# Three reorderings in a two-layer graph-attention kernel: one low part on VectorE and ScalarE, one mask product on GpSimd, two weight loads on the DMA queue

## The chip, the cores and the metric

The kernel runs on one core of a Trainium2 chip. The metric is the device time of one execution in microseconds (us). The core has TensorE (PE, matrix products), VectorE (DVE), ScalarE (ACT), GpSimd (POOL) and SyncE (SP), which here issues every DMA. The engines run their own instruction lists in order and meet at semaphores only.

## The reference

Per batch element (128 of them, 64 rows of 768 numbers) two layers of graph attention are computed on normalised rows. Cut to what matters:

```
h = max(layernorm(x), 0)
for l in range(2):
    u_left  = (h @ (h @ W_left[l].T).T)  / sqrt(768)     # 64 x 64 scores
    u_right = (h @ (h @ W_right[l].T).T) / sqrt(768)
    u = u_left on and above the diagonal of adj, u_right below it
    e = exp(u) * adj
    attention = e / (e.sum(axis=2) + 1e-10)
    ctx = attention @ (h @ W_lin[l].T + b_lin[l])
    h = relu(layernorm_ddof1(ctx) * ln_a[l] + ln_b[l])
out = x + h
```

## The kernel before

**Units.** Eight batch elements (512 rows) make a unit; 16 units of layer 0 (0 to 15) are followed by 16 of layer 1 (16 to 31). Layer 0 writes its rows to a tensor `h1` in DRAM, and layer 1 reads them back.

**Precision.** Every fp32 operand is split into two fp16 halves, a high and a low one: high = the rounded number, low = what is left. A product is three fp16 products (high by high, high by low, low by high). So each result that is used again takes two steps: ACT writes its high part (`m_high`, `v_high`, `h_hi`) and then DVE, or POOL for the rows, writes its low part (`m_low`, `v_low`, `h_lo`).

**Products.** Except in unit 0, a matrix product of 2 x 2 blocks is done with seven block products in Strassen's manner, here numbered 1 to 7; their sums are made on DVE and ACT (`t1`, `u2`, `u4`, `c11`, `c22`, `c21`, with `v_` ahead for v) in three slots of a tile `stage`. A unit has three jobs for the scores (`m_p1` to `m_p7`) and two for v, the rows times the third weights (`v_p1` to `v_p7`, job j = 0 and 1). v has eight blocks, named (j, 11), (j, 12), (j, 21), (j, 22). Each block's low part counts up one semaphore, `v_lo_done`, so the order in which the blocks are finished is fixed by a table, `V_ORDER`.

The order of the instructions on each engine is written out by hand, in one function `unit` per engine. At the end of a unit PE does `v_p6(1)`, `v_p7(1)`, `v_p5(1)`, then the next unit's `m_p1(0)`, `v_p3(1)`, and so on. `v_p6` and `v_p5` of one job write the same PSUM bank, so DVE moves the result of the first away (`v_u2`, "the move of the second half's sum") before the second may start:

```
def v_p5(n, par, j):
    pe.wait_ge(s_vu2, 2 * fast_before(n) + j + 1)
    v_passes(n, par, j, 5)
```

On DVE the end of a unit is L1250 `v_c21(0)`, two low parts L1257 `v_low(1,11)` and `v_low(0,21)`, then L1214 `v_u2(1)`. Each `v_low` waits for ACT's high part of the same block (L869).

**Rows of the next unit.** While a unit is computed, the rows of the next one are prepared in pieces A11, A12, A21, A22 and sums S1 to S4: ACT writes the high part of a piece into one of three slots of `ring` (L804), POOL the low part (L657), and SP sends the pair through a DMA transpose into `hop`. A slot is free again when the transpose of three pieces earlier has landed.

**Context.** The attention product of unit n - 1 is done during unit n, in four parts `context(n - 1, i)`, i = 0 to 3. Each is read out by DVE's `c_stats` and `c_center` (L1355, which writes one of two slots of `z`) before the next may overwrite its PSUM banks; `c_center(2)` also waits until the store of part 0 (`h_rows<-z`) has landed, since it writes the same slot. POOL's `c_pow` (L681) stands between `c_stats` and `c_affine`.

**Change of layers.** The weights of layer 1 lie split in DRAM (`next_m`, `next_v`). SP loads them in units 15 and 16 with `load_weights(job)`: jobs 0 to 2 into `w_hi` and `w_lo` (1344 KB each), job 3, that of v, into `wv_hi` and `wv_lo` (2016 KB each). All DMAs of SP run through one queue. In unit 16 (`begins` is true) SP issues, in this order: rows, mask, adjacency, bias, both halves of v's weights, the four transposes of A11 to A22, the stores of the context rows. POOL begins each unit but the first with `tri_mask` (L685), which waits for the mask's DMA.

## Time and profile before

| | |
|---|---|
| median of 3 runs | 2328.35 us (2328.33 to 2331.72) |
| the profiled execution | 2327.21 us, its span 2325.5 us |
| PE busy | 2275.5 us, 98% of the span |
| DVE, ACT, POOL busy | 77%, 40%, 40% |
| mean granted clock of PE | 0.997 |
| chain that ended last | PE 85%, DVE 8%, issue 3%, ACT 2% |

PE's busy time is modelled: a matrix instruction is shown at its full length in the pipe, and the next one starts before its end. So idle time in the views begins only after the modelled end, and a shorter pause is seen by comparing the starts of two instructions. A wait is put down to the engine whose semaphore came last.

### The profile page before, as it was taken

The page shows a single profiled execution, that of the slowest core. Times are in us where ns is not written, and L with a number is a line of the kernel's source. Part 1 is how long each engine was busy: PE and PEld are TensorE (multiplying, and loading weights), DVE is VectorE, ACT ScalarE, POOL GpSimd, SP SyncE. Part 2 cuts the span into 40 slices and gives each one's busy share as a digit, 9 for nine tenths or more (in the row PEclk, how much of TensorE's full clock was granted, in tenths as well). Part 3 has the DMA queues.
Part 4 walks back from the last instruction along what each step waited for, and adds up shares of the span by engine and source line. Part 5 has one row for each costly group of instructions (what it writes and reads, how often), then busy time and mean ns, then how long its engine had stood idle before and what let it go on. Part 6 is the DMA issues. An engine that isn't in the chain of part 4 may idle for free.

```text
span 2325.5 us, 53682 instructions
## 1 busy us (share of the span) xinstructions
PE 2275.5 (98%) x21674; PEld 1809.0 (78%) x21674; DVE 1789.0 (77%) x3373; ACT 928.3 (40%) x1754; POOL 931.9 (40%) x983
## 2 busy tenths in 40 slices
PE   7899999999999999999999999999999999999998
PEld 6678777788777887777877778877778877778875
DVE  8877888778788888887667677787677777777777
ACT  6344343443443443443433434334333333343332
POOL 3344443444434534434434344344344343343420
PEclk9999999999999999999999999999999999999999
DMA  7334544454445445445585455544554545445531
GB/s 224 82 86 118 116 118 113 112 119 127 102 113 133 102 123 127 108 110 130 160 257 122 104 120 120 130 119 110 117 123 117 130 106 112 131 110 127 128 98 62
DMA packets 493352, 282.91 MB, mean 122 GB/s; under 512 B 413744, under 2 KB 442288, under 8 KB 492080
## 3 DMA queue, kind: packets, MB, share of 16 engines
q1 hardware_dynamic: 493104, 279.48, 48.3%
q8 instruction: 171, 2.80, 0.5%
q14 instruction: 77, 0.63, 0.1%
HBM read 117.57 MB, written 62.72 MB: 78 GB/s over the span
## 4 chain that ended last, share of the span: by engine, by line
PE 85%; DVE 8%; issue 3%; ACT 2%; DMA 1%; POOL 1%; DVEq 0%; ACTq 0%; SPq 0%
PE ps_a L1652 10%; PE ps_a L1648 10%; PE ps_a L1650 10%; PE ps_b L1652 5%; PE ps_b L1648 5%; PE ps_b L1650 5%; PE ps_a L1662 4%; PE ps_a L1666 4%; PE ps_a L1664 4%; PE ps_d L1652 2%; PE ps_d L1648 2%; PE ps_d L1650 2%; PE ps_s L1865 2%; PE ps_b L1664 2%; PE ps_b L1662 2%
## 5 line engine op out<-in xcount | busy, mean ns | idle before, releaser
L657 POOL TENSOR_TENSOR ring<-xr,ring 128x384 f16<-128x384 f32 x496 | 498.4, 1020 | 709.0 <-ACT ring L804 709.0
L1648 PE MATMUL ps_a<-hop,w_hi 128*128 128x256 f16 x2232 | 608.5, 273 | 0.0
L1652 PE MATMUL ps_a<-hop,w_lo 128*128 128x256 f16 x2232 | 608.4, 273 | 0.0
L1650 PE MATMUL ps_a<-hop,w_hi 128*128 128x256 f16 x2232 | 608.4, 273 | 0.0
L1194 DVE TENSOR_TENSOR m_lo<-stage,m_hi 128x512 f16<-128x512 f32 x279 | 216.1, 775 | 141.4 <-ACT m_hi L852 141.4
L852 ACT ACTIVATE m_hi<-stage 128x512 f16<-128x512 f32 x279 | 174.9, 627 | 374.1 <-DVE stage L1182 217.2
L1648 PE MATMUL ps_b<-hop,w_hi 128*128 128x256 f16 x1116 | 304.2, 273 | 1.1 <-DVE stage L1176 1.1
L1652 PE MATMUL ps_b<-hop,w_lo 128*128 128x256 f16 x1116 | 304.2, 273 | 0.0
L1650 PE MATMUL ps_b<-hop,w_hi 128*128 128x256 f16 x1116 | 304.2, 273 | 0.0
L804 ACT ACTIVATE ring<-xr 128x384 f16<-128x384 f32 x496 | 250.7, 512 | 84.1 <-DMA hop<-ring 68.9
L1648 PEld LDWEIGHTS ps_a<-hop,w_hi 128*128 128x128 f16 x2232 | 218.5, 98 | 36.1
L1650 PEld LDWEIGHTS ps_a<-hop,w_hi 128*128 128x128 f16 x2232 | 218.5, 98 | 36.0
L1662 PE MATMUL ps_a<-wv_hi,hop 128*128 128x384 f16 x720 | 235.0, 326 | 5.8 <-DVE stage L1214 5.0
L1652 PEld LDWEIGHTS ps_a<-hop,w_lo 128*128 128x128 f16 x2232 | 218.4, 98 | 25.4
L1664 PE MATMUL ps_a<-wv_lo,hop 128*128 128x384 f16 x720 | 234.7, 326 | 0.0
L1666 PE MATMUL ps_a<-wv_hi,hop 128*128 128x384 f16 x720 | 234.7, 326 | 0.0
L685 POOL TENSOR_TENSOR mask<-mask,tri 128x512 f32<-128x512 f32 x32 | 40.8, 1276 | 379.7 <-DMA mask<-adj_rows 379.7
L1324 DVE BATCH_NORM_STATS2 c_bn<-ps_c 128x6 f32<-128x384 f32 x252 | 128.7, 552 | 43.3 <-PE ps_c L1884 42.5
L1865 PE MATMUL ps_s<-hop,m_hi 128*128 128x64 f16 x1536 | 146.9, 194 | 11.9 <-DVE m_lo L1188 8.5
L1368 DVE SCALAR_TENSOR_TENSOR z<-z,c_scale,b_bc 128x768 f32<-128x768 f32 x126 | 142.1, 1128 | 14.4 <-DVE c_scale L1365 0.5
L1865 PEld LDWEIGHTS ps_s<-hop,m_hi 128*128 128x128 f16 x1536 | 137.3, 99 | 19.0 <-DVE m_lo L1188 9.0
L1652 PE MATMUL ps_d<-hop,w_lo 128*128 128x256 f16 x558 | 152.1, 273 | 0.0
(345 smaller groups left out, 5304.4 us busy)
## 6 DMA issues: line engine op xcount, KB each, us to landing
h_rows<-z SPq DMA_DIRECT2D x64, 384.0 KB, 3.0
xr<-h_rows SPq DMA_DIRECT2D x64, 384.0 KB, 3.8
xr<-x_rows SPq DMA_DIRECT2D x62, 384.0 KB, 3.9
res<-x_rows SPq DMA_DIRECT2D x62, 384.0 KB, 4.0
out<-z SPq DMA_DIRECT2D x62, 384.0 KB, 2.9
mask<-adj_rows SPq DMA_DIRECT2D x32, 256.0 KB, 2.7
hop<-ring SPq DMA_TRANSPOSE x496, 2.8
next_m<-res SPq DMA_DIRECT2D x54, 128.0 KB, 2.1
```

The lines of the kernel that those rows point to most:

```text
L657: nc.gpsimd.tensor_tensor(to[:, 1, :], piece_at(pair_rows(r), i), to[:, 0, :], ALU.subtract).then_inc(s_lo, 1)
L804: nc.scalar.activation(piece_ring(r, i)[:, 0, :], piece_at(pair_rows(r), i), ACT.Copy).then_inc(s_hi, 1)
L852: nc.scalar.activation(m_at(m_hi, c), m_part(stage[:, slot_of(c), :]), ACT.Copy).then_inc(s_m_hi, 1)
L1194: nc.vector.tensor_tensor(m_at(m_lo, c), m_part(stage[:, slot_of(c), :]), m_at(m_hi, c), ALU.subtract).then_inc(s_m_lo, 1)
L1368: nc.vector.scalar_tensor_tensor(rows_of(n, i), rows_of(n, i), c_scale[:, i:i + 1], b_bc[:], ALU.mult, ALU.add).then_inc(s_z2, 1)
L1648: nc.tensor.matmul(to, w_hi[:, i, w, k, at], h[:, k, :], start=(fresh and oo == 0 and k == 0), stop=False, skip_group_check=True)
L1650: nc.tensor.matmul(to, w_hi[:, i, w, k, at], h[:, HK + k, :], start=False, stop=False, skip_group_check=True)
L1652: ins = nc.tensor.matmul(to, w_lo[:, i, w, k, at], h[:, k, :], start=False, stop=(k == HK - 1), skip_group_check=True)
L1662: nc.tensor.matmul(to, h[:, k, at], wv_hi[:, w, k, :], start=(fresh and k == 0), stop=False, skip_group_check=True)
L1664: nc.tensor.matmul(to, h[:, k, at], wv_lo[:, w, k, :], start=False, stop=False, skip_group_check=True)
L1666: ins = nc.tensor.matmul(to, h[:, HK + k, at], wv_hi[:, w, k, :], start=False, stop=(k == HK - 1), skip_group_check=True)
L1865: nc.tensor.matmul(to, hi, h[:, o % HK, at], start=(o == 0 and blk == 0 and q == 0), stop=False, skip_group_check=True)
```

## The change

Three things are moved; no instruction is added or dropped, and nothing else is computed.

1. In units 1 to 30 the block (0, 21) of v goes ahead of (1, 11) in `V_ORDER`. On DVE `v_low(0,21)` and `v_u2(1)` go ahead of `v_low(1,11)`, on ACT `v_high(0,21)` ahead of `v_high(1,11)`.
2. In unit 16 POOL does `tri_mask` behind the low parts of A11 to A22 instead of first.
3. The load of the weights of job 2 goes from the end of unit 15 behind the first rows of unit 16; of v's weights the low half goes behind the four transposes A11 to A22.

DVE at the end of unit 2, before; `v_lo` are the low parts, L1250 is `v_c21(0)`, L1214 `v_u2(1)`, L1105 a low part of the next layer's weights:

```order
L1257 TENSOR_TENSOR v_lo<-mask,v_hi 128x384 [waits v_hi_done]
L1250 SCALAR_TENSOR_TENSOR stage<-ps_b,stage 128x384 [waits v_u2_read,p4_done]
L1257 TENSOR_TENSOR v_lo<-stage,v_hi 128x384 [waits v_hi_done] x2
L1214 SCALAR_TENSOR_TENSOR stage<-ps_a,blin_bc 128x384 [waits p6_done,v_lo_done]
L1105 SCALAR_TENSOR_TENSOR res<-res 128x512 [waits part_hi_done]
```

And the same place now, where these lines are L1261, L1268, L1225 and L1116:

```order
L1268 TENSOR_TENSOR v_lo<-mask,v_hi 128x384 [waits v_hi_done]
L1261 SCALAR_TENSOR_TENSOR stage<-ps_b,stage 128x384 [waits v_u2_read,p4_done]
L1268 TENSOR_TENSOR v_lo<-stage,v_hi 128x384 [waits v_hi_done]
L1225 SCALAR_TENSOR_TENSOR stage<-ps_a,blin_bc 128x384 [waits p6_done,v_lo_done]
L1268 TENSOR_TENSOR v_lo<-stage,v_hi 128x384 [waits v_hi_done]
L1116 SCALAR_TENSOR_TENSOR res<-res 128x512 [waits part_hi_done]
```

One low part stands between `v_c21(0)` and `v_u2(1)` instead of two; the other one follows the move.

SP from the end of unit 15 into unit 16, before (L478 the rows, L461 and L464 the weights, L489 transposes, L525 the stores of context rows):

```order
L461 DMA w_hi<-next_m 128x5376 [waits p4_done,part_kept]
L461 DMA w_lo<-next_m 128x5376
L478 DMA xr<-h_rows 128x768 [waits h_lo_done,rows_stored1,rows_stored0]
L478 DMA xr<-h_rows 128x768
L502 DMA mask<-adj_rows 128x512 [waits v_lo_done]
L504 DMA adj_e<-adj_pairs 128x256 [waits att_done]
L557 DMA blin_bc<-b_lin 128x768 [waits v_c12_done]
L464 DMA wv_hi<-next_v 128x8064 [waits p4_done,part_kept]
L464 DMA wv_lo<-next_v 128x8064
L489 DMA_TRANSPOSE hop<-ring 128x6x128 [waits p4_done,h_lo_done]
L489 DMA_TRANSPOSE hop<-ring 128x6x128 [waits h_lo_done] x3
L525 DMA h_rows<-z 128x768 [waits z_affine_done] x2
```

And now:

```order
L484 DMA xr<-h_rows 128x768 [waits h_lo_done,rows_stored1,rows_stored0]
L484 DMA xr<-h_rows 128x768
L462 DMA w_hi<-next_m 128x5376 [waits p4_done,part_kept]
L462 DMA w_lo<-next_m 128x5376
L508 DMA mask<-adj_rows 128x512 [waits v_lo_done]
L510 DMA adj_e<-adj_pairs 128x256 [waits att_done]
L565 DMA blin_bc<-b_lin 128x768 [waits v_c12_done]
L465 DMA wv_hi<-next_v 128x8064 [waits p4_done,part_kept]
L495 DMA_TRANSPOSE hop<-ring 128x6x128 [waits p4_done,h_lo_done]
L495 DMA_TRANSPOSE hop<-ring 128x6x128 [waits h_lo_done] x3
L470 DMA wv_lo<-next_v 128x8064
L531 DMA h_rows<-z 128x768 [waits z_affine_done] x2
```

The low half of v's weights has moved from ahead of the four transposes to between them and the stores; the other weights from ahead of the rows to behind them.

The diff, cut to its core:

```diff
@@ -351,13 +351,15 @@
             return r + 2 * t if r < 2 else 2 * r + t
 
 
-        V_ORDER = ((0, 11), (0, 22), (0, 12), (1, 11), (0, 21), (1, 22), (1, 12), (1, 21))
-
+        V_ORDER = ((0, 11), (0, 22), (0, 12), (0, 21), (1, 11), (1, 22), (1, 12), (1, 21))
+
+        FIRST_V_ORDER = ((0, 11), (0, 22), (0, 12), (1, 11), (0, 21), (1, 22), (1, 12), (1, 21))
         LAST_V_ORDER = tuple((j, c) for j in range(2) for c in (11, 12, 21, 22))
         M_ORDER = (11, 22, 12, 21)
 
         def v_count(n, j, c):
-            return 8 * n + (LAST_V_ORDER if n == UNITS - 1 else V_ORDER).index((j, c)) + 1
+            order = FIRST_V_ORDER if n == 0 else LAST_V_ORDER if n == UNITS - 1 else V_ORDER
+            return 8 * n + order.index((j, c)) + 1
 
         def m_count(job, c):
             return 4 * job + M_ORDER.index(c) + 1
@@ -456,13 +458,17 @@
                 parts = JOB_PARTS * (job + 1) if job < 3 else PARTS
                 sp.wait_ge(s_part_out, 128 * parts)
                 sp.wait_ge(s_p[4], 5 * (NGROUP - 1) + (job + 1 if job < 3 else 5))
-                for s, home in enumerate((w_hi, w_lo) if job < 3 else (wv_hi, wv_lo)):
-                    if job < 3:
-                        sp.dma_start(home[:, job].rearrange("p w k c -> p (w k c)"),
-                                     next_m[job, s].rearrange("p w f -> p (w f)")).then_inc(s_home[job], 16)
-                    else:
-                        sp.dma_start(home[:].rearrange("p w k c -> p (w k c)"),
-                                     next_v[s].rearrange("p w f -> p (w f)")).then_inc(s_home[job], 16)
+                for s, home in enumerate((w_hi, w_lo) if job < 3 else ()):
+                    sp.dma_start(home[:, job].rearrange("p w k c -> p (w k c)"),
+                                 next_m[job, s].rearrange("p w f -> p (w f)")).then_inc(s_home[job], 16)
+                if job == 3:
+                    sp.dma_start(wv_hi[:].rearrange("p w k c -> p (w k c)"),
+                                 next_v[0].rearrange("p w f -> p (w f)")).then_inc(s_home[job], 16)
+
+
+            def load_low_weights():
+                sp.dma_start(wv_lo[:].rearrange("p w k c -> p (w k c)"),
+                             next_v[1].rearrange("p w f -> p (w f)")).then_inc(s_home[3], 16)
 
             def load_rows(n, layer, j):
                 r = 2 * (n + 1) + j
@@ -534,6 +540,8 @@
                 if has_next(n):
                     place["buf"] = 1 - par
                     load_rows(n, nl, 0)
+                if begins:
+                    load_weights(2)
                 if has_part(n):
                     load_part(n)
                 if first:
@@ -567,6 +575,8 @@
                     place["pair"] = 0
                     for i in (A11, A12, A21, A22):
                         transpose(n, r, i)
+                if begins:
+                    load_low_weights()
                 if has_part(n):
                     keep_part(n, 0)
                 if has_before(n):
@@ -613,8 +623,6 @@
                         transpose(n, r + 1, i)
                 if has_part(n):
                     keep_part(n, 3)
-                if ends:
-                    load_weights(2)
 
             for t in range(2):
                 sp.dma_start(xr[:, t, :], x[2 * t * P:(2 * t + 1) * P, :]).then_inc(s_x_in[t], 16)
@@ -689,8 +697,9 @@
                 before, nl, r = has_before(n), next_layer(n, layer), 2 * (n + 1)
                 prep = has_next(n)
                 sums = prep and not is_plain(n + 1)
+                begins = is_unit(n, NGROUP)
                 place["pair"] = 0
-                if not is_plain(n):
+                if not is_plain(n) and not begins:
                     tri_mask(n)
                 if prep and nl == 0:
                     x_pow(r, 0)
@@ -705,6 +714,8 @@
                 if prep:
                     h_lo(r, A21)
                     h_lo(r, A22)
+                if begins:
+                    tri_mask(n)
                 if sums:
                     for i in (S1, S3, S2, S4):
                         h_sum(r, i)
@@ -1056,10 +1067,10 @@
                 if sums:
                     h_hi(r + 1, S3)
                 v_high(n, 0, 12)
-                v_high(n, 1, 11)
                 if sums:
                     h_hi(r + 1, S1)
                 v_high(n, 0, 21)
+                v_high(n, 1, 11)
                 if sums:
                     h_hi(r + 1, S4)
                 if has_part(n):
@@ -1563,9 +1574,9 @@
                 v_c11(n, 1)
                 v_low(n, 0, 12)
                 v_c21(n, par, 0)
-                v_low(n, 1, 11)
                 v_low(n, 0, 21)
                 v_u2(n, par, 1)
+                v_low(n, 1, 11)
                 if has_part(n):
                     part_lo(n, 3)
 
```

## Rows read from the trace of the kernel before

**Rows 1.** Waits of PE: engine, line, awaited; total us, times, longest us

```profile
PE ps_a L1662 <- DVE stage L1214: 5.0, 9, 0.9
```

**Rows 2.** Timeline of PE at `v_p5(1)`: start, us, engine, line, operation, [idle <-releaser]

```profile
247.52 0.33 PE L1666 MATMUL ps_b<-wv_hi,hop 128*128 128x384 f16 x1
247.99 0.34 PE L1662 MATMUL ps_a<-wv_hi,hop 128*128 128x384 f16 x1
...
319.32 0.34 PE L1662 MATMUL ps_a<-wv_hi,hop 128*128 128x384 f16 x1 [0.89 <-DVE stage L1214]
...
1809.05 0.34 PE L1662 MATMUL ps_a<-wv_hi,hop 128*128 128x384 f16 x1 [0.44 <-DVE stage L1214]
```

**Rows 3.** Timeline of DVE at the end of units 2 and 3

```profile
245.60 1.74 DVE L1257 TENSOR_TENSOR v_lo<-stage,v_hi 128x384 f16<-128x384 f32 x2
...
315.24 0.56 DVE L1257 TENSOR_TENSOR v_lo<-mask,v_hi 128x384 f16<-128x384 f32 x1
...
316.18 2.49 DVE L1257 TENSOR_TENSOR v_lo<-stage,v_hi 128x384 f16<-128x384 f32 x2
318.71 0.56 DVE L1214 SCALAR_TENSOR_TENSOR stage<-ps_a,blin_bc 128x384 f32<-128x384 f32 x1
```

**Rows 4.** Timeline of ACT at the same place of unit 3

```profile
315.15 0.52 ACT L869 ACTIVATE v_hi<-stage 128x384 f16<-128x384 f32 x1
315.58 0.51 ACT L804 ACTIVATE ring<-xr 128x384 f16<-128x384 f32 x1
316.30 0.52 ACT L869 ACTIVATE v_hi<-stage 128x384 f16<-128x384 f32 x1 [0.22 <-DVE stage L1250]
```

**Rows 5.** Timeline of POOL at the same place of unit 3

```profile
316.16 0.91 POOL L657 TENSOR_TENSOR ring<-xr,ring 128x384 f16<-128x384 f32 x1 [1.67 <-ACT ring L804]
317.31 0.95 POOL L657 TENSOR_TENSOR ring<-xr,ring 128x384 f16<-128x384 f32 x1 [0.24 <-ACT ring L804]
```

**Rows 6.** Timeline of PE in unit 16

```profile
1193.72 0.34 PE L1882 MATMUL ps_c<-v_hi,att_hi 128*128 128x384 f16 x1 [1.04 <-DVE z L1355]
...
1201.71 0.24 PE L1865 MATMUL ps_s<-hop,m_hi 128*128 128x64 f16 x1 [2.91 <-DVE m_lo L1194]
...
1204.27 0.34 PE L1648 MATMUL ps_a<-hop,w_hi 128*128 128x256 f16 x1
...
1208.26 0.33 PE L1882 MATMUL ps_c<-v_hi,att_hi 128*128 128x384 f16 x1
```

**Rows 7.** Windows, PE alone: stretch, us, busy (count), granted clock, DMA share, GB/s

```profile
1202.00:1204.00 2.00, 2.00 (x42) 0.50 0.74 177
```

**Rows 8.** Timeline of POOL in unit 16, the mask product

```profile
1186.56 1.27 POOL L685 TENSOR_TENSOR mask<-mask,tri 128x512 f32<-128x512 f32 x1 [15.46 <-DMA mask<-adj_rows]
```

**Rows 9.** Timeline of DVE in unit 16

```profile
1188.37 0.15 DVE L1362 TENSOR_SCALAR c_den<-c_sd 128x1 f32<-128x1 f32 x1 [3.04 <-POOL c_sd L681]
...
1192.65 1.02 DVE L1355 SCALAR_TENSOR_TENSOR z<-ps_c,c_mv,a_bc 128x768 f32<-128x768 f32 x1
...
1205.63 1.02 DVE L1355 SCALAR_TENSOR_TENSOR z<-ps_c,c_mv,a_bc 128x768 f32<-128x768 f32 x1 [2.79 <-DMA h_rows<-z]
```

**Rows 10.** Timeline of ACT in unit 16, the high part of A22

```profile
1199.60 0.52 ACT L804 ACTIVATE ring<-xr 128x384 f16<-128x384 f32 x1 [9.80 <-DMA hop<-ring]
```

**Rows 11.** Timeline of SP's DMA issues in unit 16

```profile
1180.76 0.45 SPq L464 DMA_DIRECT2D wv_lo<-next_v  x1
1189.32 13.09 SPq L489 DMA_TRANSPOSE hop<-ring  x4
1202.46 1.05 SPq L525 DMA_DIRECT2D h_rows<-z  x2
```

**Rows 12.** DMA issues, 1156 to 1206 us: count, KB each, us to landing

```profile
w_hi<-next_m SPq DMA_DIRECT2D x2, 1344.0 KB, 6.8
...
wv_hi<-next_v SPq DMA_DIRECT2D x1, 2016.0 KB, 13.7
wv_lo<-next_v SPq DMA_DIRECT2D x1, 2016.0 KB, 18.1
```

## The prediction

> **What bounds the kernel now.** I read the page first: the tensor engine (PE) is busy for 98% of the span, so time is won or lost only where PE stands still. Then the list of waits for PE: its one entry that comes back all through the kernel is L1662 waiting for VectorE's (DVE's) L1214 [rows 1]. Then the timeline of PE at these places [rows 2], and of the engines that feed them [rows 3 to 5]; last the stretch from 1175 to 1210 us, where unit 16, the first of layer 1, begins [rows 6 to 12].
>
> The recurring wait is that of the last product of a unit, `v_p5(1)`, for `v_u2(1)` (L1214), which empties the PSUM bank it writes. A 384-column product takes 0.16 us in the pipe (0.33 is its modelled length), so in unit 3 the next start is 319.32 where it could have been 318.27: 1.05 us lost, of which the view shows 0.89 as idle [rows 2]. Worked the same way from start to start, 18 of the 30 units lose time here: four like unit 3, 1.05 to 1.09 (4.28 in all); two of 0.60, as the one at 1809.05 (1.21); twelve of 0.16 to 0.36, as in unit 2, where 247.52 + 0.16 became 247.99 (3.28). Sum 8.77 us. They hide in the list's 5.0 because it leaves out stalls shorter than the modelled tail.
>
> In unit 16 PE stands still twice: 1.04 us at 1193.72 for a context product that waits for DVE's L1355, and 2.91 at 1201.71 for scores that wait for `m_low(0,21)` [rows 6]. With the tail that is 1.21 and 3.07. After the second one the granted clock is 0.50, that is 1.2 GHz [rows 7]; the scores take 2.56 (1201.71 to 1204.27) [rows 6], and about half of that, 1.2, is the clock's. Together 5.5 us.
>
> **Part one: `v_low(0,21)` and `v_u2(1)` ahead of `v_low(1,11)`; on ScalarE (ACT) `v_high(0,21)` ahead of `v_high(1,11)`.** Nothing is added; three DVE instructions change places in units 1 to 30. In unit 3 DVE ran both low parts, 2.49 us for the pair, and then L1214 at 318.71 [rows 3]. A low part alone takes 0.56 (315.24); these two took 1.25 each because GpSimd (POOL) had its subtraction L657 going from 316.16 to 317.07 [rows 5]. The rows show that they do not run side by side: DVE's pair ended at 318.67, 0.4 after POOL's second subtraction (317.31 to 318.26).
>
> After the change: `v_high(0,21)` cannot start earlier than 316.30, since it waits for `v_c21(0)`, and ends at 316.82 [rows 4]. In between DVE idles where it did `v_low(1,11)`. So `v_low(0,21)` starts at 316.86 and, alone, ends at 317.42; `v_u2(1)` runs from 317.46 to 318.02, and PE may go 0.05 later, at 318.07. PE is ready at 318.27. The stall of 1.05 goes, with 0.2 to spare. The distances from `v_c21(0)` on repeat to 0.01 us in every unit, so for the other stalls the same sum leaves 0.17 to 0.35 in layer 0 and 0.3 to 0.66 in layer 1. Where only the second low part was long, as in unit 2, `v_low(0,21)` starts no earlier than now; it gets shorter.
>
> It is alone only if POOL is done. The subtraction of piece S1 starts 0.07 after ACT's high part of S1, which moves from behind `v_high(1,11)` to ahead of it: from 315.58 to 315.15 [rows 4]. POOL's 0.91 then lies at 315.73 to 316.64 [rows 5], 0.2 before `v_low(0,21)`. The next one, for S4, comes behind ACT's `v_high(1,11)` and S4 at 317.3, when DVE is at L1214, which reads PSUM and ran 0.56 beside POOL all the same [rows 3]. The Trainium skill ("SBUF — State Buffer", section "SBUF: two separate sides") says that whichever of GpSimd and a DVE instruction with two SBUF inputs starts first holds the shared port pair for its whole length, and the other waits. By that rule a POOL start later by more than 0.2 would give the whole stall back, not a share of it; the trace agrees with whole waits here.
>
> `v_low(1,11)` comes last and is hidden: its next reader is the following unit. Behind it on DVE stand a low part of the next layer's weights (units 2 to 15) and `v_u4(1)`, which waits for the end of `v_p5(1)` anyway; PE asks for it one whole product after that. If this cover is too short, the excess is a stall of `v_p3(1)`. Value taken: -8.77. Ends: -8.8, and for POOL in the way -1.9 to -4.6 (below).
>
> **Part two: unit 16.** Three edits. (a) GpSimd's mask product L685, which sat at 1186.56 waiting for a mask behind the weights, moves behind the four first low pieces [rows 8]. So `c_pow(0)` no longer waits, DVE's 3.04 us of idle at 1188.37 shrinks, and the L1355 that ended at 1193.67 [rows 9] ends near 1190. The first stall goes. (b) The weights of w's third job go behind the rows of `load_rows` instead of ahead. The rows come earlier for ACT, whose high parts are not what PE waits for once (a) is done; PE wants these weights first right ahead of the third context product at 1208.26 [rows 6]. Value nothing; at most a part of the 1.21 of (a), and a loss of that size at worst. (c) The low half of v's weights goes behind four transposes. Now these are issued from 1189.32 [rows 11], behind 2016 KB that were issued at 1180.76 and took 18.1 us to land, at 1198.9 [rows 11, 12]; ACT's high part A22, which needs the first transpose, starts 0.7 later at 1199.60 [rows 10]. After: the transposes follow `wv_hi`, which lands 13.7 after its issue (1180.3, one issue of 0.45 ahead), at 1194.0, so A22 starts at 1194.7; from A22 to the scores it takes 2.1 now (1199.60 to 1201.71), so their data are there at 1196.8. PE wants them at 1197.43 (1201.71 less 3.07 and 1.21). The second stall goes too, and the slow clock with it.
>
> But the 2016 KB now stand ahead of the store of context rows, `h_rows<-z`, and `c_center(2)` (L1355 at 1205.63) waits for that store; the view names it [rows 9]. The last of the four transposes needs A22; from A22's start to the issue of what follows the transposes it is 2.9 now (1199.60 to 1202.46) [rows 10, 11], so `wv_lo` is issued at 1197.6. It is 18.1 - 13.7 + 0.43 = 4.8 us of pure transfer [rows 12]. The store behind it took 3.1 from issue on a nearly free queue (1202.46 to 1205.6) [rows 9, 11], so it lands 7.9 after `wv_lo`'s issue; or, from the 6.8 that 1344 KB took on a nearly free queue [rows 12], plus 1.6 for the larger size and 1.0 for the store, 9.4 after. That is 1205.5 to 1207.0. `c_center(2)` adds 1.02, and PE's third context product, which would be ready at 1208.26 - 5.5 = 1202.8 [rows 6], starts at 1206.6 to 1208.1. Behind `c_center(2)` on DVE stand `c_affine(2)`, `m_low(1,11)` and `c22(1)`; PE wants the last one three products later and is held up first by the context product. PE idle for four to five microseconds falls to the slow clock as it does today, 1.2 again. So it leaves that place 0.5 before to 1.0 after today's time; I take +0.3, about the middle. The 5.5 us are moved to another wait, not won.
>
> **Sum.** -8.77 + 0.3 = -8.5 on the profiled execution's 2327.21 (span 2325.5 and 1.7 around it), 2318.7. The median of the runs stands 1.1 above that execution: 2328.35 - 8.5 = 2319.9.
>
> **Rivals.**
> *Unit 16 gains fully.* The store does not stay behind the weights. For it: DMA packets of one transfer are spread over 16 engines, and some end early. Against: the transposes did stay behind [rows 10 to 12]. -8.77 - 5.5: 2314.1. Chance 0.15.
> *POOL still in the way in part one.* `v_low(0,21)` then takes 1.06 (unit 2: 1.74 for a pair of which the first has 0.55 and hands over 0.13 later [rows 3]) to 1.25; with 0.2 to spare a stall of 0.3 to 0.5 stays in 14 units of layer 0, 4.2 to 6.9. Against: 0.2 between POOL's end and DVE's start. With the 0.3 of unit 16 some 2325.4. Chance 0.17.
> *Slower: the store is late by more than the transfer.* If `wv_lo` again takes the 18.1 us of its row, the store lands at 1197.6 + 18.1 + 1.0 = 1216.7, the context product starts at 1217.7 and with the slow clock unit 16 costs 9.4 + 1.2 = 10.6, more than part one gives: 2330.2. It decides from a landing at about 1214. Against: these 18.1 hold the queue ahead of it, which is gone by then. Chance 0.08, a third of it with part one failing too.
> The forecast itself has 0.60; its own range, from the ends of unit 16 and half a microsecond of part one, is 2318.5 to 2322.
>
> **How the numbers follow.** 0.2% of 2328.35 is 4.7 us, about what a measurement can tell from no change: faster means under 2323.7. Forecast and first rival lie there whole (0.75), of the second rival some 0.4 (0.07): 0.82. Slower by over 2333.0: the part of the last rival in which part one fails, 0.03. The rest, 0.15, is within. The range runs from the first rival's 2313.5 to the middle of the second, 2325.
>
> **What would show it.** In the changed profile: PE's wait at the move of product 5 gone from the list or under 1 us; the low part ahead of that move 0.56 long in nearly all units; the mask product of unit 16 behind four subtractions; its scores without a wait; a new wait of 3.5 to 5.5 us at the third context product of unit 16, named after DVE's L1355 (its new line), which itself waits for the store, and a granted clock near 0.5 behind it. I am wrong if that wait is missing (then near 2314) or the low parts still take over 1 us (then near 2325).

## The result and the profile after

| | before | after |
|---|---|---|
| median, same chip, 13 runs each | 2328.33 us (2327.08 to 2331.91) | 2323.65 us (2320.95 to 2325.12) |
| ratio, 95% interval | | 0.9975 (0.9968 to 0.9983) |
| profiled execution (span) | 2327.21 (2325.5) | 2324.35 (2322.6) |
| mean granted clock of PE | 0.997 | 0.995 |

The change makes the kernel 4.7 us faster, by 0.25%. The forecast was 2319.9, in a range of 2313.5 to 2325.0: the sign and the range hold, and 3.8 us of the gain are missing. The lines of the new file: L1257 is now L1268 (`v_low`), L1250 L1261, L1214 L1225, L1194 L1205 (`m_low`), L1355 L1366 (`c_center`), L1662 L1673, L1865 L1876, L1882 L1893.

**Part one.** The list of PE's waits no longer has the entry of [rows 1]; what it has instead is (engine, line, awaited; total us, times, longest):

```profile
PE ps_c L1893 <- DVE z L1366: 9.3, 2, 6.6
PE ps_s L1876 <- DVE m_lo L1205: 1.5, 3, 1.0
```

Unit 3 in the timelines (start, us, engine, line), DVE, ACT, POOL and PE, against [rows 2 to 5]:

```profile
316.70 0.55 DVE L1261 SCALAR_TENSOR_TENSOR stage<-ps_b,stage 128x384 f32<-128x384 f32 x1
317.84 0.56 DVE L1268 TENSOR_TENSOR v_lo<-stage,v_hi 128x384 f16<-128x384 f32 x1 [0.59 <-ACT v_hi L880]
318.43 0.56 DVE L1225 SCALAR_TENSOR_TENSOR stage<-ps_a,blin_bc 128x384 f32<-128x384 f32 x1
318.91 1.14 DVE L1268 TENSOR_TENSOR v_lo<-stage,v_hi 128x384 f16<-128x384 f32 x1
```

```profile
316.10 0.51 ACT L815 ACTIVATE ring<-xr 128x384 f16<-128x384 f32 x1
```

```profile
316.68 0.91 POOL L665 TENSOR_TENSOR ring<-xr,ring 128x384 f16<-128x384 f32 x1 [1.21 <-ACT ring L815]
318.71 0.92 POOL L665 TENSOR_TENSOR ring<-xr,ring 128x384 f16<-128x384 f32 x1 [1.12 <-ACT ring L815]
```

```profile
319.08 0.33 PE L1677 MATMUL ps_b<-wv_hi,hop 128*128 128x384 f16 x1
319.25 0.33 PE L1673 MATMUL ps_a<-wv_hi,hop 128*128 128x384 f16 x1
```

POOL's subtraction ends at 317.59, the low part starts 0.25 later and takes 0.56, the move follows, and PE goes on 0.17 after its last product, without loss. From start to start this is so in all 30 units: 8.80 us of stalls before, 0.0 after. The other low part now meets POOL's second subtraction and takes 1.14, and nobody waits for it.

**Unit 16.** Before and after stand 5.89 us apart at the unit's first product (1169.86 and 1163.97). The second time in each pair below is that of `m_p3(2)`, which follows 48.43 us later where nothing disturbs a unit. Context parts are counted from 0: the product that this text, like the prediction, calls the third is part 3, the last of the unit, and it may start once DVE has centred part 2. First before, then after, with the two waits between:

```profile
1169.86 0.27 PE L1648 MATMUL ps_a<-hop,w_hi 128*128 128x256 f16 x1
1223.89 0.27 PE L1648 MATMUL ps_a<-hop,w_hi 128*128 128x256 f16 x1
```

```profile
1163.97 0.27 PE L1659 MATMUL ps_a<-hop,w_hi 128*128 128x256 f16 x1
...
1192.72 0.20 PE L1876 MATMUL ps_s<-hop,m_hi 128*128 128x64 f16 x1 [0.96 <-DVE m_lo L1205]
...
1204.84 0.50 PE L1893 MATMUL ps_c<-v_hi,att_hi 128*128 128x384 f16 x1 [6.61 <-DVE z L1366]
...
1222.73 0.27 PE L1659 MATMUL ps_a<-hop,w_hi 128*128 128x256 f16 x1
```

54.03 us before, 58.76 after: the unit became 4.7 longer, against the 0.3 of the forecast. The first stall of [rows 6] is gone. The second shrank from 3.07 to 1.12 (in a repeat, below, to 0.15). The new one, at the third context product, costs 6.78 (6.61 of idle and the tail). Behind it the granted clock is 0.50, that is 1.2 GHz (stretch, us, busy, granted clock, DMA share, GB/s):

```profile
1205.50:1207.50 2.00, 2.00 (x9) 0.50 0.00 0
```

The chain that leads there, on POOL, DVE, ACT and SP, against [rows 8 to 11]:

```profile
1192.08 1.72 POOL L693 TENSOR_TENSOR mask<-mask,tri 128x512 f32<-128x512 f32 x1
```

```profile
1187.50 0.14 DVE L1373 TENSOR_SCALAR c_den<-c_sd 128x1 f32<-128x1 f32 x1
...
1203.77 1.02 DVE L1366 SCALAR_TENSOR_TENSOR z<-ps_c,c_mv,a_bc 128x768 f32<-128x768 f32 x1 [9.92 <-DMA h_rows<-z]
```

```profile
1190.60 0.52 ACT L815 ACTIVATE ring<-xr 128x384 f16<-128x384 f32 x1 [6.63 <-DMA hop<-ring]
```

```profile
1169.87 0.37 SPq L462 DMA_DIRECT2D w_hi<-next_m  x1
...
1174.57 0.52 SPq L465 DMA_DIRECT2D wv_hi<-next_v  x1
1182.39 11.02 SPq L495 DMA_TRANSPOSE hop<-ring  x4
1193.47 0.57 SPq L470 DMA_DIRECT2D wv_lo<-next_v  x1
1194.09 1.81 SPq L531 DMA_DIRECT2D h_rows<-z  x2
```

The DMA view around 1174 and around 1194 us (KB each, median us from issue to landing), against [rows 12]:

```profile
wv_hi<-next_v SPq DMA_DIRECT2D x1, 2016.0 KB, 15.3
```

```profile
wv_lo<-next_v SPq DMA_DIRECT2D x1, 2016.0 KB, 9.3
h_rows<-z SPq DMA_DIRECT2D x2, 384.0 KB, 9.9
```

The first store, issued at 1194.09 right behind `wv_lo`, lets DVE go at 1203.77, 10.3 after `wv_lo`'s issue; PE's product follows 1.07 later.

**The account of the profiled pair.** Moves -8.8, unit 16 +4.7, and +1.5 in unit 1, where the same pause of 2.7 us was followed by a slow clock in this execution of after and not in that of before; small items -0.3, not traced further. Together -2.9, as the two executions differ.

### The profile page after: what moved, and what is told of

Its sections match the earlier page's. It is cut to its first block, busy times and chain, and to the rows that moved or that the text cites. A ratio compares the mean times of both kernels' runs of the same rounds, so it can differ in the third digit from the quotient of the medians.

```text
span 2322.6 us, 53682 instructions
## 1 busy us (share of the span) xinstructions
PE 2274.9 (98%) x21674; PEld 1811.0 (78%) x21674; DVE 1779.5 (77%) x3373; ACT 927.2 (40%) x1754; POOL 917.4 (40%) x983
## 4 chain that ended last, share of the span: by engine, by line
PE 92%; DVE 5%; DMA 1%; ACT 1%; issue 1%; POOL 0%; SPq 0%; DVEq 0%; ACTq 0%
PE ps_a L1661 10%; PE ps_a L1659 10%; PE ps_a L1663 10%; PE ps_a L1673 5%; PE ps_a L1677 5%; PE ps_a L1675 5%; PE ps_b L1661 5%; PE ps_b L1659 5%; PE ps_b L1663 5%; PE ps_b L1675 3%; PE ps_b L1673 3%; PE ps_b L1677 3%; PE ps_d L1661 2%; PE ps_d L1659 2%; PE ps_d L1663 2%; PE ps_s L1876 2%
## 5 line engine op out<-in xcount | busy, mean ns | idle before, releaser
L665 POOL TENSOR_TENSOR ring<-xr,ring 128x384 f16<-128x384 f32 x496 | 482.9, 987 | 738.3 <-ACT ring L815 738.3
L1205 DVE TENSOR_TENSOR m_lo<-stage,m_hi 128x512 f16<-128x512 f32 x279 | 215.4, 772 | 140.5 <-ACT m_hi L863 140.5
L1673 PE MATMUL ps_a<-wv_hi,hop 128*128 128x384 f16 x720 | 234.8, 326 | 0.0
L1366 DVE SCALAR_TENSOR_TENSOR z<-ps_c,c_mv,a_bc 128x768 f32<-128x768 f32 x125 | 127.2, 1018 | 40.5 <-DMA h_rows<-z 28.0
L1876 PE MATMUL ps_s<-hop,m_hi 128*128 128x64 f16 x1536 | 145.8, 194 | 10.3 <-DVE m_lo L1199 8.8
L1661 PE MATMUL ps_d<-hop,w_hi 128*128 128x256 f16 x558 | 152.1, 273 | 0.0
L1659 PE MATMUL ps_d<-hop,w_hi 128*128 128x256 f16 x558 | 152.1, 273 | 0.0
```

Of the source, the lines that this page charges most:

```text
L665: nc.gpsimd.tensor_tensor(to[:, 1, :], piece_at(pair_rows(r), i), to[:, 0, :], ALU.subtract).then_inc(s_lo, 1)
L1205: nc.vector.tensor_tensor(m_at(m_lo, c), m_part(stage[:, slot_of(c), :]), m_at(m_hi, c), ALU.subtract).then_inc(s_m_lo, 1)
L1659: nc.tensor.matmul(to, w_hi[:, i, w, k, at], h[:, k, :], start=(fresh and oo == 0 and k == 0), stop=False, skip_group_check=True)
L1661: nc.tensor.matmul(to, w_hi[:, i, w, k, at], h[:, HK + k, :], start=False, stop=False, skip_group_check=True)
L1673: nc.tensor.matmul(to, h[:, k, at], wv_hi[:, w, k, :], start=(fresh and k == 0), stop=False, skip_group_check=True)
L1876: nc.tensor.matmul(to, hi, h[:, o % HK, at], start=(o == 0 and blk == 0 and q == 0), stop=False, skip_group_check=True)
```

## The experiments

Each was timed beside the kernel before on one chip. "Length" is unit 16 from its first product to `m_p3(2)`, "moves" the stalls at `v_p5(1)` in all 30 units, both of the profiled execution, in us.

| kernel | time | before, same job | ratio (95%) | moves | length |
|---|---|---|---|---|---|
| before | 2328.33 | | | 8.80 | 54.03 |
| after | 2323.65 | 2328.33 | 0.9975 (0.9968 to 0.9983) | 0.0 | 58.76 |
| after again | 2324.48 | 2327.23 | 0.9985 (0.9976 to 0.9994) | 0.0 | 58.57 |
| part one alone | 2320.23 | 2325.35 | 0.9979 (0.9970 to 0.9988) | 0.0 | 54.98 |
| part one alone, again | 2320.11 | 2329.99 | 0.9953 (0.9941 to 0.9965) | 0.0 | 54.84 |
| part two alone | 2328.31 | 2325.35 | 1.0015 (1.0006 to 1.0024) | 4.57 | 58.09 |
| part one and the mask | 2319.93 | 2325.35 | 0.9975 (0.9966 to 0.9984) | 0.1 | 56.35 |
| low half behind the stores | 2314.24 | 2325.35 | 0.9953 (0.9941 to 0.9966) | 0.0 | 49.86 |
| the same, again | 2315.42 | 2329.99 | 0.9935 (0.9923 to 0.9946) | 0.0 | 51.07 |
| the same, w early | 2314.29 | 2329.99 | 0.9928 (0.9915 to 0.9940) | 0.0 | 48.91 |
| both halves behind the stores | 2314.46 | 2327.23 | 0.9946 (0.9933 to 0.9958) | 0.35 | 48.96 |
| both halves ahead of the stores | 2323.86 | 2327.23 | 0.9985 (0.9977 to 0.9994) | 0.0 | 59.21 |
| part one on DVE only | 2318.95 | 2327.23 | 0.9967 (0.9955 to 0.9979) | 0.0 | 55.85 |
| before again | 2330.69 | 2329.99 | 1.0003 (0.9994 to 1.0012) | 6.57 | 54.30 |

### The two parts by themselves

*Part one alone* takes part two out of the changed kernel; *part two alone* puts the old order of v back, in the table (shown) and in the calls of DVE and ACT:

```diff
-        V_ORDER = ((0, 11), (0, 22), (0, 12), (0, 21), (1, 11), ...
+        V_ORDER = ((0, 11), (0, 22), (0, 12), (1, 11), (0, 21), ...
```

> Part one alone: the order of the blocks of v is the new one, GpSimd and the DMA queue in unit 16 stand as before. Theory (part one gains all 18 stalls, 8.8 us, and unit 16 of the changed kernel gives 4 to 5 of them back because the store of context rows stands behind the low weights of v): 2319.5 us, no wait of PE for the move of product 6, unit 16 with its two old stalls of 1.2 and 3.1 us. Rival (unit 16 is neutral, and part one gives less in time than its stalls, since the clock or other waits take it back): 2323.6, the same as the changed kernel.

> Part two alone: mask product and both weight loads as in the changed kernel, the blocks of v in the order of before. Theory: slower than before by what unit 16 loses net, 4 to 5 us: about 2333, with 18 waits for the move of product 6 as before. Rival (unit 16 neutral): 2328.

Part one alone is faster than the whole change (2320.2 against 2323.7 and 2324.5), and part two alone is 3.0 slower than before on the same chip, where 4 to 5 were expected: its unit 16 is 4.1 longer than that of before. The third context product of part two alone shows the wait that the forecast named, at its size in the changed kernel:

```profile
1207.23 0.50 PE L1893 MATMUL ps_c<-v_hi,att_hi 128*128 128x384 f16 x1 [6.55 <-DVE z L1366]
```

Part one alone gained 5.1 and not 8.8, though the 18 stalls are gone. Two causes show. It gives 0.9 back in unit 16, where PE comes earlier and meets the same transfers and masks (length 54.98). The first wait is at `v_p3(1)`, where the prediction looked for a loss, but `v_low(1,11)` is not its cause: DVE's `v_u4(1)` stands behind a low part of the weights, whose high part ACT wrote late because it had waited 3.13 for a slot of `ring`. Then come the two old stalls, and 1.0 more at the third context product; the slow clock behind the scores did not come in this execution:

```profile
1167.25 0.34 PE L1670 MATMUL ps_a<-wv_hi,hop 128*128 128x384 f16 x1 [0.58 <-DVE stage L1231]
...
1189.90 0.34 PE L1890 MATMUL ps_c<-v_hi,att_hi 128*128 128x384 f16 x1 [1.88 <-DVE z L1363]
...
1197.49 0.20 PE L1873 MATMUL ps_s<-hop,m_hi 128*128 128x64 f16 x1 [2.51 <-DVE m_lo L1202]
```

The other cause is in the kernel before: part two alone has the old order of v and lost only 4.57 at the moves, with none of the six stalls over 0.5 us. In unit 3 of it, DVE and POOL:

```profile
316.46 1.74 DVE L1268 TENSOR_TENSOR v_lo<-stage,v_hi 128x384 f16<-128x384 f32 x2
```

```profile
316.44 1.34 POOL L665 TENSOR_TENSOR ring<-xr,ring 128x384 f16<-128x384 f32 x1 [1.67 <-ACT ring L815]
```

In [rows 3, 5] POOL starts at 316.16 and DVE at 316.18; POOL takes its 0.91 and DVE's pair 2.49. Here the shown starts are again 0.02 apart in the same order, and it is POOL that is held up (1.34) while the pair takes 1.74. Which of them comes first cannot be read from the shown starts, and 0.75 us of DVE's time hang on it. The Trainium skill ("SBUF — State Buffer", section "SBUF: two separate sides") has the first of the two keep the port pair for its whole instruction; both outcomes agree with that.

### The kernel before again, and part one again

> The kernel before once more, with a profile of its own. Theory (in the old order DVE's v_low(1,11) and POOL's subtraction of S1 start within some 0.02 us of each other and either may be first; where POOL is, the pair of low parts takes 2.49 us and the stall at the move is 0.6 to 1.1, else 1.74 and 0 to 0.4): the count of stalls over 0.5 us is another one than the six of the first profile, anything from none to sixteen, and the sum of the stalls at the move lies between 4.5 and 17 us; where they are few the execution is shorter by about as much. Rival (the six are fixed by the program): stalls over 0.5 us in the same six units and a sum of 8.8 within 0.3.

> Part one alone a second time, on the chip of this call. Theory (its gain against the kernel before varies with the number of races that the kernel before loses, its own time does not): no stall at the move in any of the 30 units, 5 to 9 us below the kernel before, and 4 to 7 above the kernel with the low half behind the stores. Rival (the gain is the 8.8 of the first profile): 8.8 below within 1.

The old order lost 6.57 this time: one stall of 1.06 in layer 0 and two of 0.61 in layer 1, the rest as ever. Unit 3, which lost 1.05 in [rows 2, 3], now has the short pair (DVE, then POOL):

```profile
316.57 1.73 DVE L1257 TENSOR_TENSOR v_lo<-stage,v_hi 128x384 f16<-128x384 f32 x2
```

```profile
316.55 2.52 POOL L657 TENSOR_TENSOR ring<-xr,ring 128x384 f16<-128x384 f32 x2 [1.67 <-ACT ring L804]
```

So six stalls over 0.5, three and none in three executions, two of them of one and the same program: the rival of a fixed number fell. At the 90 unit ends of these three profiles POOL's shown start is 0.02 to 0.03 ahead of DVE's every time, and the first low part takes either 0.55 (79 times) or 1.30 to 1.31 (7 times in the first profile of before, 4 in this one, never with part two alone), nothing between. In two jobs on one chip the kernel before had medians of 2325.35 and 2329.99, single runs from 2322.9 to 2335.2, while part one alone stayed at 2320.23 and 2320.11. Its gain was 5.1 and then 9.9; the second is above the 5 to 9 expected. That lost races are all of this spread is argued from three profiles, not shown for every run: the one profiled here is the fastest of its 12 runs (2325.68).

### Where the gain of unit 16 went

*Low half behind the stores* is the changed kernel with one call moved down, past the first two stores of context rows:

```diff
-                if begins:
-                    load_low_weights()
                 if has_part(n):
                     keep_part(n, 0)
...
+                if begins:
+                    load_low_weights()
```

> The changed kernel with one DMA issue moved: the low half of v's weights goes behind the stores of context parts 0 and 1 instead of ahead of them. Theory (store behind the weights): the stall of the third context product in unit 16, 6.8 us, goes, with the slow clock behind it; the 1.1 us at the scores stays; about 2315. Rival (the loss in unit 16 comes from the rows that were put ahead of the third job's weights, or from the mask product): no change, 2323.6.

> The changed kernel with the low half of v's weights behind the first two stores, a second time, to have it beside part one alone and beside the kernel with (b) undone. Theory (unit 16's two stalls and its slow clock, 5.5 us, are won once the stores are not behind the weights): 4 to 7 below part one alone, 9 to 14 below the kernel before. Rival (the first time was an accident of the run): within 2 us of part one alone.

> The changed kernel a second time, on whichever chip the kernels beside it run on, so that its distance to them is read on one chip. Theory (unit 16 gives back what its two removed stalls won, because the stores of context rows stand behind the low half of v's weights): the third context product of unit 16 waits 6 to 7 us again, and the time lies 2 to 6 us above that of the kernel with the low half behind the stores, some 2 to 5 below the kernel before. Rival (the 6.8 us were an accident of one execution): the wait at the third context product is under 3 us and the time is that of the kernel with the low half behind the stores.

2314.24 and 2315.42, against 2323.65 and 2324.48 for the change as it is, in other jobs; against the kernel before on the same chip, 11.1 and 14.6 faster (9 to 14 expected of the second) instead of 4.7 and 2.8. Of the 6.78 at the third context product 0.93 are left, because the store is issued first and lands before the weights (1.43 in the second time; SP, then DVE and PE):

```profile
1191.15 1.05 SPq L531 DMA_DIRECT2D h_rows<-z  x2
1192.24 1.90 SPq L470 DMA_DIRECT2D wv_lo<-next_v  x1
```

```profile
1195.60 1.02 DVE L1366 SCALAR_TENSOR_TENSOR z<-ps_c,c_mv,a_bc 128x768 f32<-128x768 f32 x1 [4.07 <-DMA h_rows<-z]
```

```profile
1196.68 0.34 PE L1893 MATMUL ps_c<-v_hi,att_hi 128*128 128x384 f16 x1 [0.77 <-DVE z L1366]
```

There is no slow clock in unit 16 either, and the 1.1 at the scores, expected to stay, went to 0.1 (its length is 49.86, near the 48.43). This settles the cause: not the bytes, but that the store stood behind them. The repeat of the changed kernel has the wait again, 6.95 us of idle; it lies 9 to 10 above the kernels with the store ahead, not the 2 to 6 expected of it.

Two more kernels move `wv_hi` as well: *both halves behind the stores* and *both ahead of them* (behind the transposes, where the call for the low half stays):

```diff
-                    load_weights(3)
...
+                    load_weights(3)
+                    load_low_weights()
```

> The changed kernel with both halves of v's weights issued behind the first two stores of context rows. Theory (what stands ahead in the queue is waited for whole, and these weights themselves are wanted late): the transposes then follow the bias, ACT's high part of A22 comes 5 us or more earlier, the scores of unit 16 lose nothing, the third context product loses under 1 us, and the time is 0 to 2 below the kernel with only the low half behind the stores. Rival (the weights are wanted early): the first v product of unit 16 waits for wv_hi or wv_lo, some 3 to 8 us, and the time rises by that.

> The changed kernel with both halves of v's weights between the four transposes and the stores: twice the bytes ahead of the stores. Theory (the store waits for what is issued ahead of it, each half 5 us of transfer or more): the transposes land at once, the scores of unit 16 lose nothing, the weights start 4 to 8 us earlier than the low half does in the changed kernel, but the two halves take 14 to 18 us together, so the store lands 2 to 8 us later than in the changed kernel, the third context product waits 8 to 14 us, and the time is 1 to 7 above the changed kernel. Rival (the store waits for something else, a slot or the semaphore of the affine step): the same wait of 6 to 7 us as in the changed kernel, and the same time.

Behind the stores is 10.0 us faster than the changed kernel on the same chip (2314.46 against 2324.48), and both halves are early enough: PE waits for neither, the scores and the third context product lose nothing one could see, length 48.96. The time is that of the low half alone in the other job, though; 0 to 2 were expected, and about nothing came. Ahead of the stores the expectation missed. I had said 2 to 8 later than in the changed kernel; the third context product came 41.17 after the unit's first product, against 40.87 there:

```profile
1188.06 0.52 SPq L465 DMA_DIRECT2D wv_hi<-next_v  x1
1188.62 0.42 SPq L470 DMA_DIRECT2D wv_lo<-next_v  x1
1189.10 1.01 SPq L531 DMA_DIRECT2D h_rows<-z  x2
```

```profile
wv_hi<-next_v SPq DMA_DIRECT2D x1, 2016.0 KB, 8.2
wv_lo<-next_v SPq DMA_DIRECT2D x1, 2016.0 KB, 13.9
h_rows<-z SPq DMA_DIRECT2D x2, 384.0 KB, 14.6
```

The two halves took 14.4 together, as expected, but the stores were issued 4.4 earlier after the unit's first product (25.72 against 30.12), since the transposes no longer stood behind `wv_hi`; so the longer wait ended at the same time. The store waited 14.6 instead of 9.9: the theory of the queue is borne out by that, not by the time, which came out as the rival had it. The Trainium skill ("DMA: Bandwidth & Descriptors", section "Queues, rings and completion order") has descriptors started in the order of their ring, while completion need not be; in these runs the store landed behind the weights each time it was issued behind them.

### The mask product, and the weights of w

*Part one and the mask* adds edit (a) to part one; *w early* is the kernel with the low half behind the stores in which edit (b) is undone:

```diff
                     load_rows(n, nl, 0)
-                if begins:
-                    load_weights(2)
...
                     keep_part(n, 3)
+                if ends:
+                    load_weights(2)
```

> Part one and the mask product of unit 16 behind the four low pieces; all DMAs as before. Theory: the first stall of unit 16 (1.2 us, context waiting for the centring) goes, but the scores still wait for transposes that land behind both halves of v's weights, so their stall grows by the same 1.2: 2319.5, as part one alone. Rival (the mask product ahead was the cause of both stalls): 2314 to 2315.

> The kernel with the low half of v's weights behind the first stores, and edit (b) undone: the weights of w's third job are issued at the end of unit 15 again, ahead of the rows. Theory (PE wants these weights late and the rows are wanted by ACT, whose high parts PE does not wait for): unit 16 starts the same, context 2 and the scores lose under 1 us more, and the time is that of the kernel with (b) within 1.5 us. Rival (the rows matter, since the first transposes hang on them): the scores of unit 16 stall by 1 to 3 us and the time rises by that.

With (a) alone the first stall goes and its time turns up at the scores, which wait for the transposes behind both halves:

```profile
1196.58 0.24 PE L1875 MATMUL ps_s<-hop,m_hi 128*128 128x64 f16 x1 [4.29 <-DVE m_lo L1204]
```

4.29 of idle instead of 2.51, and the time is that of part one (2319.93 against 2320.23): (a) pays only together with (c).

Edit (b), priced at nothing, lengthens unit 16 by 1 to 2 us in the profiles: 48.91 without it, 49.86 and 51.07 with it. The times alone do not show it: 2314.29 without, 2315.42 with it on the same chip, the ranges just touching (2312.91 to 2314.63, 2314.29 to 2316.61), and 2314.24 with it in the other job. First from issue to landing of `wv_hi`, then the scores, each without (b) and with it:

```profile
wv_hi<-next_v SPq DMA_DIRECT2D x1, 2016.0 KB, 13.9
```

```profile
wv_hi<-next_v SPq DMA_DIRECT2D x1, 2016.0 KB, 14.9
```

```profile
1192.59 0.19 PE L1876 MATMUL ps_s<-hop,m_hi 128*128 128x64 f16 x1
```

```profile
1192.52 0.20 PE L1876 MATMUL ps_s<-hop,m_hi 128*128 128x64 f16 x1 [0.61 <-DVE m_lo L1205]
```

The third context product loses 1.4 with (b) in this pair, and nothing without it. The rows were put ahead of 2688 KB, and what stands behind these in the queue lands later: in the changed kernel `w_hi` is issued 5.90 after the unit's first product (1169.87 less 1163.97), and `wv_hi` lands 25.9 after it; in the kernel before it was 3.79 (less 1169.86) and 24.2:

```profile
1173.65 1.27 SPq L461 DMA_DIRECT2D w_hi<-next_m  x1
```

### How much room part one has

*Part one on DVE only* leaves ACT in the old order, so that POOL's subtraction of S1 comes 0.43 later; unit 16 is that of before (cut to ACT's calls):

```diff
                 v_high(n, 0, 12)
+                v_high(n, 1, 11)
                 if sums:
                     h_hi(r + 1, S1)
                 v_high(n, 0, 21)
-                v_high(n, 1, 11)
```

> Part one on DVE alone: DVE does v_low(0,21) and v_u2(1) ahead of v_low(1,11), ACT keeps the order of before, unit 16 is that of before. Then ACT's high part of the sum S1 ends later by 0.43 us, and with it POOL's subtraction starts at about 0.45 us behind v_c21(0) instead of about 0.0, and v_low(0,21) meets it. Theory (whichever of the two starts first keeps the other out until it is done): v_low(0,21), which starts 0.6 behind v_c21(0), waits until POOL's 0.9 us are over and takes 1.1 to 1.3 us instead of 0.56; stalls of 0.2 to 0.6 us come back at the move in the 14 units of layer 0, 3 to 8 us in all, and the time is 3 to 8 above that of part one on both engines. Rival (the two run beside each other, what matters is only that one low part fewer stands ahead of the move): 0.56 us, no stall, the time of part one on both engines.

```profile
318.23 0.63 DVE L1269 TENSOR_TENSOR v_lo<-stage,v_hi 128x384 f16<-128x384 f32 x1 [0.59 <-ACT v_hi L881]
```

```profile
317.54 0.92 POOL L668 TENSOR_TENSOR ring<-xr,ring 128x384 f16<-128x384 f32 x1 [1.67 <-ACT ring L816]
```

The low part starts while POOL has 0.23 to go and takes 0.63 instead of 0.56. No move is late, and the time is no longer than that of part one in the other jobs. So the expectation of 1.1 to 1.3 us missed: it had counted POOL's start from the start of `v_c21(0)`, and that of the low part from its end. By that sum, too, the two meet for 0.2 only, and what is lost is no more than POOL has left. A longer meeting was not tried. The move on ACT gives nothing that shows in this kernel.

## The prediction, point by point

- *The stalls at the moves all go, with room to spare, POOL out of the way.* Held in all 30 units; among the other kernels with the new order two lost something in one unit, 0.35 (both halves behind the stores) and 0.07 (the mask).
- *They are worth 8.77.* This was one execution's count. The mechanism was right and the size was not a constant: the old order lost 8.80, 6.57 and 4.57 in three executions, since the race of `v_low(1,11)` and the subtraction of S1 falls one way or the other. The prediction took "four like unit 3, two of 0.60" for a property of the program. Some 4.6 were lost even where POOL won no race. In the profiled pair the 8.8 did come, since its before was the execution that had been counted.
- *A POOL start later by more than 0.2 gives the whole stall back.* Wrong: at 0.43 later it cost 0.07 and no stall. The rival "POOL still in the way" was therefore given more chance, and a higher price, than it had. That L1214 ran beside POOL is not in the rows named for it (POOL had ended at 318.26, L1214 began at 318.71); the changed kernel shows it, with 0.56 for the move from 318.43 and POOL busy from 318.71.
- *(a) frees the first stall.* Held; the context product of part 2 starts without a wait and POOL's product stands behind the four low pieces.
- *(b) is worth nothing.* Wrong by 1 to 2 us of unit 16 in the profiles, to the worse, though within the noise of the times: the prediction asked who wants the rows and the weights, and not what stands behind these in the same queue.
- *(c) the second stall and its slow clock go.* Mostly: the scores still lost 1.12. The landing of `wv_hi` was put at 13.7 after its issue and took 15.3 (14.2 in the repeat; 13.9 where (b) was undone), so A22 started at 1196.5 on the clock of before, not 1194.7.
- *The store lands 7.9 to 9.4 behind the issue of `wv_lo`, and the third context product starts at 1206.6 to 1208.1.* The wait is there, at the place and with the cause named; its size is not. `wv_lo` itself took 9.3, where 4.8 and 8.4 were the two bounds, and the store came at 10.3. With the 1.8 that `wv_lo` was issued late (1199.4 on that clock for 1197.6) the product started at 1210.7, 3.4 beyond the middle of the forecast.
- *The slow clock behind it costs 1.2 again.* It cost 2.3 (that product and `m_p3(1)` took 5.20 instead of 2.94), and 2.4 to 2.7 in the three other profiles with this wait: the 1.2 were taken from a pause less than half as long.
- *Unit 16 net +0.3.* It was +4.7: 4.4 more, 3.4 and 1.1 (rounded) from the last two points. This is the term that failed. Its range of -0.5 to +1.0 took only the transfer of `wv_lo` as uncertain; the landing of `wv_hi` and the length of the slow clock, each taken from one row, were as uncertain, and all three add up along one chain.
- *The time.* 2323.65 lies in the stated range, 2313.5 to 2325, but outside the forecast's own, 2318.5 to 2322. The range reached so far up for the sake of the rival "POOL still in the way", whose mechanism did not come; by the time alone one would have taken it for the cause. That the range held is luck; the timelines tell the two apart.
- The rival "unit 16 gains fully" is what the kernel becomes with one call moved: 2314.24 where the rival said 2314.1. So near a hit is chance: against the kernel before in the same job it gained 11.1, and 14.6 the second time, where the rival had 14.3.

## What to carry to other kernels

On a queue that works in order, ask of a moved load not who waits for it, but what stands behind it: 2 MB ahead of a store of 384 KB made the store land 10 us after its issue, and one call moved below two stores won 9 to 10 us, at least twice what the change as a whole did. A stall that hangs on which of two engines comes first, where their shown starts are 0.02 us apart, is no fixed cost; one profile shows one draw, and its count should be priced as a range. A stall removed ahead of a stage that is bound by transfers comes back in that stage, as the mask product alone showed.

## What was not expected of the hardware

The clock behind a pause is not the same from one execution to the next. The pause of 2.7 us in unit 1 was followed by 1.2 GHz in some executions of one and the same kernel, not in others; in the changed kernel's first profile, then before's:

```profile
131.50:133.50 2.00, 2.00 (x10) 0.50 0.69 135
```

```profile
131.50:133.50 2.00, 2.00 (x20) 1.00 0.65 126
```

The repeat of the changed kernel did not have it; 7 of the 14 profiles here did. It is worth 1.5 us. In unit 16 of the kernel before, an idle time of 2.91 was followed by 0.50 [rows 6, 7], and one of 2.48 in its second profile by 1.00; with part one alone one of 2.51 by 1.00, and in its second profile one of 2.45 by 0.50. After the 6.6 to 7.5 us of the changed kernel and its like it was 0.50 in each of four profiles.

A transfer of 2016 KB took 4.8 us behind another of its kind [rows 12], but 5.7 and 6.3 in the two kernels that keep both halves together behind the transposes, where a further transpose was issued while it ran, and 8.2 to 9.7 from its own issue on a nearly free queue.
